# Value products over four query blocks, and exponents issued ahead of the probability copies

**Profile.** The page is one execution under the profiler, slowest core; times in us unless marked ns, Lnnn a source line. Parts: engine busy times, 40 slices in busy tenths (PEclk is TensorE's granted clock), DMA queues, the critical chain, the costliest instruction groups (busy, mean ns, idle before and its releaser), DMA issues.

```text
span 869.5 us, 16300 instructions
## 1 busy us (share of the span) xinstructions
PE 810.2 (93%) x6032; PEld 705.7 (81%) x6032; DVE 643.1 (74%) x1115; ACT 522.9 (60%) x993; POOL 462.0 (53%) x516
## 2 busy tenths in 40 slices
PE   5989789879889899998999999999999999999998
PEld 4666677769767778877989999899999999998877
DVE  6989999999897666557666676666776666767754
ACT  6878999999873221135656556556565555656322
POOL 3521899989991703616555465554655545554100
PEclk9999899999999899999999999999999999999999
DMA  7663611211101301761011110111110111203000
GB/s 249 215 205 120 246 42 57 63 42 49 49 26 36 109 1 37 263 246 37 13 37 50 37 43 11 35 50 37 50 28 11 49 38 49 76 4 132 1 25 25
DMA packets 29742, 62.93 MB, mean 72 GB/s; under 512 B 2688, under 2 KB 15776, under 8 KB 29152
## 3 DMA queue, kind: packets, MB, share of 16 engines
q1 hardware_dynamic: 29664, 61.89, 21.4%
HBM read 48.05 MB, written 13.83 MB: 71 GB/s over the span
## 4 chain that ended last, share of the span: by engine, by line
PE 63%; POOL 8%; DVE 5%; ACT 5%; issue 5%; POOLq 0%; ACTq 0%; DVEq 0%
PE psum L316 19%; PE psum L317 18%; PE psum L318 18%; POOL weighted L2038 8%; PE psum L1030 7%; ACT decay L1244 2%; DVE neg_max L1790 1%; PE psum L1017 1%; DVE oT_lo L1810 1%; ACT oT_hi L1392 1%; DVE states L1636 1%; ACT scaledT L1263 1%; ACT probs L1375 1%; DVE f_tanh L1695 0%; DVE hid_lo L1749 0%
## 5 line engine op out<-in xcount | busy, mean ns | idle before, releaser
L1929 POOL TENSOR_SCALAR probs<-probs,row_inv 128x128 f32<-128x128 f32 (+7 forms) x128 | 96.9, 757 | 182.2 <-DVE row_inv L1796 182.1
L2038 POOL TENSOR_TENSOR weighted<-states,rows 128x512 f32<-128x512 f32 x128 | 155.2, 1251 | 7.7 <-DVE states L1636 5.8
L1386 ACT ACTIVATE pT_hi<-psum 128x512 fp32r<-128x512 f32 (+2 forms) x186 | 84.2, 487 | 101.1 <-PE psum L1030 101.1
L1375 ACT ACTIVATE probs<-psum,neg_max 128x128 f32<-128x128 f32 (+7 forms) x128 | 95.2, 743 | 24.0 <-DVE neg_max L1790 19.8
L1804 DVE TENSOR_TENSOR pT_lo<-psum,pT_hi 128x512 fp32r<-128x512 f32 (+2 forms) x186 | 96.9, 549 | 10.5 <-ACT pT_hi L1386 9.3
L1790 DVE TENSOR_REDUCE neg_max<-psum 128x1 f32<-128x128 f32 (+7 forms) x128 | 95.5, 747 | 7.8 <-PE psum L1017 7.3
L743 PE MATMUL psum<-ident,scaledT 128*128 128x128 f32 x496 | 80.7, 287 | 19.9 <-DVE states L1636 13.1
L1244 ACT ACTIVATE decay<-dt,aneg 128x512 f32<-128x512 f32 x124 | 88.7, 715 | 7.1 <-DVE states L1636 6.9
L1030 PE MATMUL psum<-ident,probs 128*128 128x128 f32 x576 | 85.4, 275 | 5.2 <-DVE pT_lo L1804 4.1
L318 PE MATMUL psum<-pT_hi,v_lo 128*128 128x256 f32 (+1 forms) x308 | 86.7, 282 | 0.0
L317 PE MATMUL psum<-pT_lo,v_hi 128*128 128x256 f32 (+1 forms) x308 | 86.6, 281 | 0.0
(11 more groups left out here) (209 smaller groups left out, 2251.0 us busy)
## 6 DMA issues: line engine op xcount, KB each, us to landing
rows<-bc_dram SPq DMA_DIRECT2D x33, 256.0 KB, 3.2
xn<-q_dram SPq DMA_DIRECT2D x16, 512.0 KB, 4.0
idx<-in_indices SPq DMA_DIRECT2D x8, 696.0 KB, 5.5
wq_raw<-in_Wq SPq DMA_DIRECT2D x8, 512.0 KB, 3.9
q_dram<-qstage SPq DMA_DIRECT2D x1, 4096.0 KB, 13.5
q_dram<-qstage SPq DMA_DIRECT2D x1, 3072.0 KB, 13.6
wgu_hi<-wgu_dram SPq DMA_DIRECT2D x2, 1392.0 KB, 7.7
wgu_lo<-wgu_dram SPq DMA_DIRECT2D x2, 1392.0 KB, 8.1
```

The source lines that it names most:

```text
L1375: nc.scalar.activation(dst, src, ACT.Exp, bias=neg_max[:, h, i:i + 1], accum_out=row_sum[:, h, i:i + 1]).then_inc(exp_done, 1)
L2038: nc.gpsimd.tensor_tensor(weighted[c], state(j), rows[s % 3][:], ALU.mult).then_inc(weighed, 1)
```

**Timings so far.**

| what | value |
|---|---|
| median of 3 runs | 870.82 us |
| profiled execution, its own time | 871.31 us |
| its span in the profile | 869.5 us |
| TensorE matmul busy, share of span | 810.2 us, 93% |
| VectorE, ScalarE, GpSimd busy | 74%, 60%, 53% |
| mean granted TensorE clock, share of full | 0.988 |
| TensorE's waits for another engine in 420 to 810 us, all together | 1.2 us in 4 waits |
| start of one pass to start of the next, in the timeline from 600 us | 0.23 us at 512 columns, 0.17 us at 384, 0.12 us at 256 |
| the three passes of a 128-column product, start to start | 0.06, 0.11, 0.12 us |

**Reference program.**

```python
q = (x @ Wq + bq).reshape(b, h, t, dh)            # 16 heads of 128, 1024 tokens
k = (x @ Wk + bk).reshape(b, t, h, dh).transpose(0, 2, 3, 1)
v = (x @ Wv + bv).reshape(b, t, h, dh).transpose(0, 2, 1, 3)
logits = jnp.einsum('bhtd,bhds->bhts', q, k) * scale
weights = jax.nn.softmax(logits + mask, axis=-1)  # mask: causal
out = jnp.einsum('bhts,bhsd->bhtd', weights, v)
out = out.transpose(0, 2, 1, 3).reshape(b, t, h * dh)
return out @ Wo + bo
```

**Change tried.** In heads 0 to 14 a value product covers four query blocks (512 columns): that of blocks 0 to 3 is made in step 5, that of blocks 4 to 7 in step 0 of the next head. Head 15 keeps slabs of two blocks. K units move to steps 0 and 1, V and O units to steps 2 to 5. A third buffer of probabilities is added, so the exponent of n+2 waits for the transposes of block n-1 instead of those of block n. ScalarE's loop issues the exponent of n+2 before the high copies of block n; the loops of VectorE and GpSimd keep their order, apart from the steps of the units and slabs. One wait moves in the load of the last feed-forward weights.

```diff
-        pT = [ap_.pair("pT0", [P, NT, SLAB])]
+        pT_wide = [ap_.pair("pT0", [P, NT // 2, BANK])]
...
+        def probs_at(n):
+            if n % 3 < 2:
+                return probs[n % 3]
+            return third_first if n < TOK // P else third_last if n >= (NH - 1) * TOK // P else third
...
-        pT.append(cursor(top - 2 * 4 * NT * SLAB).pair("pT1", [P, NT, SLAB]))
+        pT_wide.append(cursor(top - 2 * 4 * NT * BANK).pair("pT1", [P, NT, BANK]))
...
+        def slab(n):
+            h, i = divmod(n, NT)
+            if h < NH - 1:
+                return 2 * h + i // 4, i // 4 * 4, 4
+            return WIDE + i // 2, i // 2 * 2, 2
+
+        def slabs_at(n):
+            h, i = divmod(n, NT)
+            if h == NH - 1:
+                return [n - 1] if i % 2 == 0 else []
+            if i == 5:
+                return [n - 2]
+            return [n - 1] if i == 0 and h else []
...
-            if i in (0, 2) and h + 1 < NH:
-                units.append(("K", h + 1, i // 2))
-            for t in {1: (0,), 3: (1,), 5: (2,), 7: (3,)}.get(i, ()):
+            if i in (0, 1) and h + 1 < NH:
+                units.append(("K", h + 1, i))
+            for t in {2: (0,), 3: (1,), 4: (2,), 5: (3,)}.get(i, ()):
...
             def values(n):
...
-                product(e, acc, [(vh(j), cut(pT_pair, slice(None), j, slice(None))) for j in range(i)], last=False)
-                mm = product(e, acc[:, P:SLAB], [(vh(i), cut(pT_pair, slice(None), i, slice(P, SLAB)))], first=False)
+                product(e, acc, [(vh(j), cut(pT_pair, slice(None), j, slice(0, count * P)))
+                                 for j in range(first + 1)], last=False)
+                for d in range(1, count):
+                    mm = product(e, acc[:, d * P:count * P],
+                                 [(vh(first + d), cut(pT_pair, slice(None), first + d, slice(d * P, count * P)))],
+                                 first=False, last=d == count - 1)
                 mm.then_inc(pv_made, 1)
...
             def exp(n):
                 h, i = divmod(n, NT)
                 e.wait_ge(max_done, n + 1)
-                if n >= 2:
-                    e.wait_ge(turned, turned_before(n - 1))
+                if n >= 3:
+                    e.wait_ge(turned, turned_before(n - 2))
...
             for n in range(NH * NT):
...
-                turned_hi(n)
                 if n + 2 < NH * NT:
                     exp(n + 2)
+                turned_hi(n)
                 for u in units_at[n]:
                     unit(u)
-                if n % 2 == 0 and n:
-                    value_hi(n - 1)
+                for m in slabs_at(n):
+                    value_hi(m)
```

More of the change, by code:

```diff
@@ L235, in hybrid_block @@
         q = [ap_.pair(f"q{i}", [P, TOK]) for i in range(2)]
-        pT = [ap_.pair("pT0", [P, NT, SLAB])]
+        wide_at = ap_.at
+        pT_wide = [ap_.pair("pT0", [P, NT // 2, BANK])]
+        pT_last = cursor(wide_at).pair("pT_last", [P, NT, SLAB])
         qstage0 = cursor(first, ap_.at).tile("qstage0", [P, HH, NH, HTOK])
+        third_at = [0, ap_.at]
         kT = [ap_.pair(f"kT{i}", [P, TOK]) for i in range(2)]
-        v2 = [ap_.pair(f"v2{i}", [P, NT, 2 * DH]) for i in range(2)]
+        v2 = [ap_.pair("v20", [P, NT, 2 * DH])]
+        third_at[0] = ap_.at
+        v2.append(ap_.pair("v21", [P, NT, 2 * DH]))
         probs = [ap_.tile(f"probs{i}", [P, TOK]) for i in range(2)]
+        third_first = cursor(third_at[0]).tile("third_first", [P, TOK])
+        third_last = cursor(third_at[1]).tile("third_last", [P, TOK])
+        third = cursor(ap_.at).tile("third", [P, TOK])
+        def probs_at(n):
+            if n % 3 < 2:
+                return probs[n % 3]
+            return third_first if n < TOK // P else third_last if n >= (NH - 1) * TOK // P else third
         qstage = [qstage0, cursor(late).tile("qstage1", [P, HH, NH, HTOK])]
-        pT.append(cursor(top - 2 * 4 * NT * SLAB).pair("pT1", [P, NT, SLAB]))
+        pT_wide.append(cursor(top - 2 * 4 * NT * BANK).pair("pT1", [P, NT, BANK]))
         q_raw = [xn[:, i * NT // 2:(i + 1) * NT // 2].rearrange("p t c -> p (t c)").rearrange(
@@ L367, in hybrid_block @@
         last_units = {0: ("N", 2), 1: ("O", NP - 1, 3), 4: ("N", 3)}
+        WIDE = 2 * (NH - 1)
+        def slab(n):
[10 more added lines that the diff above has]
+            return [n - 1] if i == 0 and h else []
+        SLABS = WIDE + NT // 2
         def turned_home(s):
-            return v2[0] if s % 2 and s >= NH * NT // 2 - 4 else pT[s % 2]
+            return pT_wide[s % 2] if s < WIDE else (pT_last, v2[0])[s % 2]
         def step_units(n):
@@ L403, in hybrid_block @@
             loop_jobs += units_at[n]
-            if n % 2 == 0 and n:
-                loop_jobs.append(n // 2 - 1)
-        loop_jobs.append(NH * NT // 2 - 1)
+            loop_jobs += [slab(m)[0] for m in slabs_at(n)]
+        loop_jobs.append(SLABS - 1)
         loop_jobs += last_units.values()
@@ L453, in score_views @@
             if step == BANK:
-                return probs[n % 2][:, 0:width], both.rearrange("p a b -> p (a b)")[:, 0:width]
-            return (probs[n % 2][:, 0:width].rearrange("p (a b) -> p a b", b=step), both[:, :, 0:step])
+                return probs_at(n)[:, 0:width], both.rearrange("p a b -> p (a b)")[:, 0:width]
+            return (probs_at(n)[:, 0:width].rearrange("p (a b) -> p a b", b=step), both[:, :, 0:step])
         def turned_before(n):
@@ L468, in load_ffn_weights @@
             for i in range(2):
-                if f == 1 and i == 1:
-                    e.wait_ge(pv_made, NH * NT // 2 - 4)
+                if f == 1 and i == 0:
+                    e.wait_ge(pv_made, WIDE)
                 e.dma_start(f32(wgu[i][:]), wgu_dram[i]).then_inc(ld["wgu"], 16)
@@ L987, in pe_unit @@
                 if a == NP - 1:
-                    e.wait_ge(oT_lo, 8 * a + 4 + b + 1)
+                    e.wait_ge(oT_lo, WIDE + b + 1)
                 elif b == 0:
-                    e.wait_ge(oT_lo, 8 * (a + 1))
+                    e.wait_ge(oT_lo, 4 * (a + 1))
                 for t in range(2):
@@ L1030, in turn @@
                         mm = e.transpose(psum[:, 4 + t % 2, (j - a) * P:(j - a + 1) * P],
-                                         probs[n % 2][:, j * P:(j + 1) * P], ident[:])
+                                         probs_at(n)[:, j * P:(j + 1) * P], ident[:])
                     mm.then_inc(turned, 1)
@@ L1035, in values @@
                 h, i = divmod(n, NT)
-                s = n // 2
+                s, first, count = slab(n)
                 e.wait_ge(pT_lo, turned_before(n + 1))
-                if i == 1:
+                if n % NT == count - 1:
                     e.wait_ge(unit_done, unit_no[("V", h // 2, NT // 2 - 1)] + 1)
                 wait_job_bank(e, s)
-                acc = psum[:, job_bank(s), 0:SLAB]
+                acc = psum[:, job_bank(s), 0:count * P]
                 pT_pair = turned_home(s)
                 vh = lambda j: cut(v2[h // 2 % 2], slice(None), j, slice((h % 2) * DH, (h % 2 + 1) * DH))
-                product(e, acc, [(vh(j), cut(pT_pair, slice(None), j, slice(None))) for j in range(i)], last=False)
-                mm = product(e, acc[:, P:SLAB], [(vh(i), cut(pT_pair, slice(None), i, slice(P, SLAB)))], first=False)
+                product(e, acc, [(vh(j), cut(pT_pair, slice(None), j, slice(0, count * P)))
[4 more added lines that the diff above has]
+                                 first=False, last=d == count - 1)
                 mm.then_inc(pv_made, 1)
@@ L1059, in pe_attention @@
                     unit(u)
-                if n % 2 == 0 and n:
-                    values(n - 1)
+                for m in slabs_at(n):
+                    values(m)
             values(NH * NT - 1)
@@ L1379, in turned_hi @@
                 h, i = divmod(n, NT)
-                if n >= 4:
-                    e.wait_ge(pv_made, n // 2 - 1)
+                if slab(n)[0] >= 2:
+                    e.wait_ge(pv_made, slab(n)[0] - 1)
                 for g, (a, b) in enumerate(groups(i)):
@@ L1388, in value_hi @@
             def value_hi(n):
-                s = n // 2
+                s = slab(n)[0]
                 e.wait_ge(pv_made, s + 1)
-                dst, src = value_views(s)
+                dst, src = value_views(n)
                 nc.scalar.activation(dst[0], src, ACT.Identity,
@@ L1407, in act_attention, with value_views @@
             for n in range(NH * NT):
-                if n in (0, 2):
+                if n in (0, 4):
                     e.wait_ge(q_half_stored if n == 0 else q_end_stored, 16)
-                turned_hi(n)
                 if n + 2 < NH * NT:
                     exp(n + 2)
+                turned_hi(n)
                 for u in units_at[n]:
                     unit(u)
-                if n % 2 == 0 and n:
-                    value_hi(n - 1)
+                for m in slabs_at(n):
+                    value_hi(m)
```

(16 more changed lines are left out.)

**Estimate beforehand.** The prediction took serial VectorE and ScalarE work to bound the changed kernel: 30.5 us a head with handoffs, plus 2 in step 0. Heads of 31 to 34 us instead of 26 add 80 to 130 us: 982 us, range 940 to 1015.

**After the run.** Run time went up by 10.8%.

The kernel after takes 965.22 us (median of 4, 964.59 to 965.91) beside 871.92 us before: a ratio of 1.108, 95% interval 1.105 to 1.110, 93 us more. The profiled execution has a span of 964.1 us and a mean granted TensorE clock of 0.970 (0.988 before). TensorE's busy share falls from 93% to 86%.

What follows compares the result with a forecast made beforehand.

Steps and rivals of the forecast that it cites:

- ScalarE's order: In each attention step, the exponent of n+2 ahead of the high copies of n makes VectorE and ScalarE work serially.
- TensorE bound before, about 26 us a head: In attention before the change, TensorE's passes stand back to back and set the pace, about 26 us a head.
- The wider products save about 0.3 us a head: In TensorE's value products, dropping two narrow 128-column products a head saves about 0.3 us, 5 us in all.
- A ring of 30.5 us a head: Row maxima, exponents, copies and reciprocals of VectorE and ScalarE run in series: 29.5 us a head, 30.5 with handoffs.
- 2 us in step 0 in which VectorE stands for the value product: In step 0, TensorE takes some 6 us behind the last low copy; the ring's work covers some 4.
- A third buffer doesn't shorten the ring: In the attention steps, a third buffer of probabilities leaves the serial order of VectorE and ScalarE as long.
- Five to eight us a head over 16 heads, 982 us: Attention heads take 31 to 34 us instead of 26, adding 80 to 130 us; likeliest time 982 us.
- The centre: The likeliest forecast, 982 us for the whole kernel, within heads of 31 to 34 us instead of 26.

**Why the prediction was right in its direction and cause, and where steps of it missed.**

A head is eight steps, 0 to 7, one for each query block. The high and low copies take a block's transposed probabilities out of TensorE's banks in two parts, and units are the projection products that TensorE makes beside the blocks.

**The cause, shown.** The loss comes in the main from ScalarE's order, as predicted. With the exponent of block n+2 ahead of the high copies of block n, VectorE's row maximum, ScalarE's exponent and high copy and VectorE's low copy follow one another, and VectorE's next row maximum is queued behind them all: a ring between the two engines. With that order alone put into the kernel before, the time was 930.2 us (one run), 59 more. With it alone taken out of the kernel after, it was 888.2 us, which gives back 77 of the 93. The trace after shows low copies waiting 156.8 us for high copies (9.3 before) and exponents waiting 206 us for row maxima (19.8 before), while the instructions are as long as before.

The Trainium skill says in "TensorE: Matmul & The Clock Gate", section "Architectural detail: the array is 16× 32×32, not 1× 128×128", that "ACT/DVE are strict FIFO". The trace agrees: high copies whose transposes were done show 0.0 us of waiting of their own, and still start only as the exponent ahead of them ends (at 635.16, with transposes that ended at 633.02 and an exponent that ran from 634.06 to 635.18).

**TensorE bound before, about 26 us a head.** Right: heads took 26.7 us on average, and TensorE's four waits in 420 to 810 us add to 1.2 us.

**The wider products save about 0.3 us a head.** The size was right: 13.9 us of passes in two heads became 13.2. But the saving never reached the end. With the old order, the product of blocks 0 to 3 one step later and the units back in their old steps, the kernel still took 877.0 us, 6 more than before. In two of its heads TensorE waited 1.3 us, where the trace before lists no wait of it in the same two: 0.6 us in step 1, for the low copy of the larger product, and 0.7 us before transposes, for low copies that a value product had covered until it was gathered into a later step. Less the 0.7 us saved, that is most of the 0.8 us by which two heads are longer.

**A ring of 30.5 us a head, and 2 us in step 0 in which VectorE stands for the value product.** Both terms were off, and by luck the errors cancelled. In a head of 32.71 us after the change VectorE stands 3.84 us in front of the value copy of step 0 (its reciprocal ends at 613.93, the copy starts at 617.77). The rest is 28.9 us, not 30.5: an instruction starts some 0.06 to 0.1 us before the listed end of the one ahead on its engine (the reciprocal at 637.32, the unit's copy until 637.41), so the sum of listed lengths is too long. The standing was put too low in two places: TensorE's transpose, K unit and product took 6.9 us (610.13 to 617.05, in part at a lower clock) where some 6 were expected, and the product's high copy on ScalarE, 0.69 us, was left out. The wait is TensorE's, as predicted, and not bound to the value copy: with that copy moved to the end of step 1 the kernel took 972.5 us (one run), and the wait reappeared in front of the next row maximum, whose scores stand behind the same product in TensorE's queue.

**A third buffer doesn't shorten the ring.** This step failed. With two buffers in the changed kernel the time was 991.0 us (one run), 26 more. The ring was drawn with VectorE and ScalarE alone. With two buffers the exponent of block n+2 also waits for the transposes of block n, which wait for low copies; in step 7 of the head looked at that adds 1.3 us, and about 0.9 of it goes with a lower clock there (eight transposes took 1.94 us, and 1.06 at a clock of 1.00). So the third buffer does let exponents run ahead, as it should. The new order alone doesn't make that wait: the kernel before with its order changed has two buffers too, and from 420 to 870 us none of its exponents waits for transposes. A third buffer was not tried in the old order by itself.

**Five to eight us a head over 16 heads, 982 us.** Measured 5.8 a head and 93 us in all. The centre took 7 us a head, from 26 to some 33; measured are 26.7 and 32.5. The base makes 0.7 us of that difference a head and the end 0.5, together about the 17 us between 982 and 965.

**What was left out.** Gathering products and units into fewer steps is a loss of its own: with the old order it cost 17 us. Step 6 is left with about 1.1 us of TensorE's work, so transposes wait for the copies of the block before. The 59 us of the order alone and these 17 make 76. The other 17 come from both together. The wait for step 0's product (57.8 us after, 21.9 with the order alone) may be where the two meet, but no run isolates that. Such a wait is not costly by itself: with the old order VectorE stood 69.7 us before its value copies (420 to 870 us), while TensorE, which set the pace there, waited 19.3 us for low copies.

**What to carry to other kernels.**

Before reordering one engine's loop, follow one step across the engines: if each wait ends with an instruction that the other engine has just done, the step costs the sum of both and not the larger. The sum of one engine's listed lengths over a step, plus those of the other that now stand in series, gave the ring here within some 5%; buffers cut only the links that pass through them. Gathering work into fewer, wider products saves passes, but the steps that lose the work must still cover the copies that run beside them.

**What the runs showed of the hardware.**

TensorE's granted clock falls after a wait, but not after every such wait. Busy time of each engine by stretch in the kernel after, then the granted clock, the DMA share and GB/s. The stretches are steps 6 and 7 up to the beginning of step 0, the rest of step 0 in two parts, and steps 6 and 7 again one head later.

```profile
605.33:610.50 5.17, 3.04 (x14) 2.62 (x15) 3.04 (x9) 2.86 (x8) 2.42 (x4) 0.74 0.36 109
610.50:614.00 3.50, 3.50 (x15) 2.80 (x15) 1.72 (x6) 1.53 (x4) 2.17 (x3) 0.89 0.22 77
614.00:618.40 4.40, 4.40 (x26) 3.64 (x26) 0.63 (x1) 0.69 (x1) 2.06 (x3) 1.00 0.17 53
638.04:643.20 5.16, 2.02 (x14) 1.79 (x15) 3.03 (x8) 2.87 (x8) 2.25 (x3) 1.00 0.40 124
```

In the first stretch TensorE stands 2.17 us, up to 607.46, and goes on at a clock that falls to 0.50 (1.2 GHz) from 608.5 to 610.5, a mean of 0.74 over the stretch: the second and third pass of the K unit there start 0.43 us apart, where 0.23 is usual at 512 columns. From 612 us it is back at 1.00 (2.4 GHz). The next head has the same wait of 2.17 us, up to 640.17, and the same 14 matmuls in the stretch, and kept 1.00. Its busy time is shorter (2.02 us of 5.16, beside 3.04 of 5.17) because its matmuls are, so the busy share here follows from the clock and doesn't tell which head will lose it. What does is not shown. The head with the fall takes 32.7 us and the one without 32.2. If the fall is all that sets them apart, it costs some 0.5 us in every second head, an estimate of 4 us of the 93. The heads also differ in their units, but in the kernel before with the new order alone, at a clock of 1.00 in both, the same two kinds of head took 30.21 and 30.16 us. With two buffers in the changed kernel, heads at 0.95 and 0.90 took 33.5 and 34.9 us. The Trainium skill ("TensorE: Matmul & The Clock Gate", section "Part 1: The HAM clock gate (the "warmup" mystery)") says that the gate follows how busy the engine has been recently. The fall right behind a wait agrees; that the next head kept its clock behind an equal wait shows that this wait alone doesn't decide it.
